# Fourth attention's first batches placed in the linear mixture's tiles, and the slot mixer's stages reordered

**Trace summary.** How to read it: one execution, slowest core, us unless ns; L and a number is a source line. 1 busy time by engine, 2 the same in 40 slices (tenths; PEclk the granted TensorE clock), 3 DMA queues, 4 the chain that set the end, 5 groups by cost and what they waited for, 6 DMA issues and landing times.

```text
span 1887.8 us, 30379 instructions
## 1 busy us (share of the span) xinstructions
PE 1638.3 (87%) x9090; PEld 1160.8 (61%) x9090; DVE 955.4 (51%) x3005; ACT 634.2 (34%) x1796; POOL 300.2 (16%) x394
## 2 busy tenths in 40 slices
PE   6899899729999899999999899799979958887776
PEld 2555555529999766666666666567755436665454
DVE  4788787422222244444443346354546546765553
ACT  3555555212332233333333242233320014442321
POOL 4545445030000300000000001000000111112000
PEclk9999999659999899999999699899988979996887
DMA  4000008059999300000000000100000030000001
GB/s 104 14 15 16 20 14 238 1 184 323 327 321 324 109 18 12 7 12 12 12 12 1 1 12 20 30 23 24 18 6 9 20 123 28 26 18 1 1 1 35
DMA packets 88417, 117.36 MB, mean 62 GB/s; under 512 B 16428, under 2 KB 80140, under 8 KB 83212
## 3 DMA queue, kind: packets, MB, share of 16 engines
q1 hardware_dynamic: 85228, 113.05, 18.8%
q0 software_dynamic: 2048, 3.29, 0.6%
q10 hardware_dynamic: 1056, 0.01, 0.0%
HBM read 104.51 MB, written 8.52 MB: 60 GB/s over the span
## 4 chain that ended last, share of the span: by engine, by line
PE 68%; issue 13%; DVE 7%; ACT 5%; DMA 3%; POOL 3%; SPq 0%; DVEq 0%; ACTq 0%; POOLq 0%
PE bank L2064 14%; PE bank L2177 7%; PE bank L2345 6%; PE bank L2150 5%; PE bank L2446 5%; PE bank L2123 4%; PE bank L2161 4%; PE bank L2207 3%; PE bank L2359 3%; PE bank L2401 3%; PE bank L2115 3%; PE bank L2417 2%; PE bank L2533 2%; DMA work<-in_F_b1c 2%; DVE work L1393 1%
## 5 line engine op out<-in xcount | busy, mean ns | idle before, releaser
L953 ACT ACTIVATE work<-bank,work 100x361 f32<-100x361 f32 (+1 forms) x272 | 158.7, 590 | 251.5 <-DVE work L1393 227.1
L2177 PEld LDWEIGHTS bank<-work 128*100 128x100 f32 x1760 | 186.8, 172 | 57.0 <-issue 29.8
L1402 DVE COPY work<-bank 128x300 f32<-128x300 f32 (+1 forms) x272 | 123.0, 489 | 184.6 <-PE bank L2161 184.0
L2177 PE MATMUL bank<-work 128*100 128x64 f32 (+1 forms) x1760 | 191.0, 260 | 12.4 <-DVE work L1402 12.4
L2345 PE MATMUL bank<-work 128*128 128x128 f32 x1280 | 151.7, 277 | 1.5 <-DMA work<-in_F_b1c 0.9
L2345 PEld LDWEIGHTS bank<-work 128*128 128x128 f32 x1280 | 149.1, 193 | 3.6 <-ACT work L1086 1.8
L1699 DVE SCALAR_TENSOR_TENSOR work<-bank,work 128x128 f32<-128x128 f32 x160 | 56.1, 350 | 180.7 <-PE bank L2345 168.1
L1393 DVE TENSOR_REDUCE work<-bank 100x1 f32<-100x361 f32 x208 | 101.9, 528 | 76.4 <-PE bank L2150 62.4
L751 POOL TENSOR_TENSOR work<-work,neg_half 100x1 f32<-100x1 f32 x96 | 53.2, 554 | 540.1 <-DVE work L1349 540.0
L2150 PE MATMUL bank<-work 64*100 64x361 f32 (+1 forms) x512 | 120.8, 549 | 1.1 <-ACT work L938 0.6
L2161 PE MATMUL bank<-ident,work 100*128 100x100 f32 x880 | 104.5, 254 | 7.3 <-ACT work L953 6.3
(11 more groups left out here) (294 smaller groups left out, 2805.4 us busy)
## 6 DMA issues: line engine op xcount, KB each, us to landing
work<-in_F_w SPq DMA_DIRECT2D x60, 1024.0 KB, 5.5
work<-in_ctxT SPq DMA_DIRECT2D x64, 135.4 KB, 2.2
work<-in_ctx SPq DMA_DIRECT2D x32, 192.0 KB, 2.5
sorted_x<-zeros SPq DMA_DIRECT2D x1, 2560.0 KB, 10.4
work<-in_F_b SPq DMA_DIRECT2D x20, 128.0 KB, 6.9
work<-sorted_x SPq DMA_DIRECT2D x20, 128.0 KB, 3.0
sorted_y<-work SPq DMA_DIRECT2D x20, 128.0 KB, 5.8
work<-in_ctx SPq DMA_DIRECT2D x32, 78.8 KB, 2.4
```

What stands on the lines that cost most here:

```text
L953: nc.scalar.activation(pr[:, 0:NK], S_bank[k][0:T, 0:NK], ACT.Exp, bias=nmax[k][0:T, :], accum_out=rsum[j][0:T, h:h + 1]).then_inc(s.exped ...
L1402: nc.vector.tensor_copy(PT[k][:, 0:CH, :], PT_bank[k][:, 0:CH * T].rearrange("p (c t) -> p c t", c=CH)).then_inc(s.probs_copied.sem, 1)
L2177: ins = nc.tensor.matmul(to, PT[k][:, c, :], values, start=(c == 0), stop=(c == CH - 1))
```

**Timings so far.**

| what | value |
|---|---|
| time, median of three runs | 1883.88 us (1882.06 to 1885.59) |
| profiled execution, its own time | 1889.61 us |
| its span in the profile | 1887.8 us |
| tensor engine busy (matmul) | 1638.3 us, 87% of the span |
| vector engine busy | 955.4 us, 51% |
| scalar engine busy | 634.2 us, 34% |
| GpSimd busy | 300.2 us, 16% |
| chain that ended last | PE 68%, issue 13%, DVE 7%, ACT 5%, DMA 3%, POOL 3% |

**Computes.**

```
x = x + jnp.tanh(g_ffn[2]) * L2_ffn(layernorm(x))      # linear mixture
x = x + jnp.tanh(g_xattn[3]) * L3_xattn(layernorm(x), ctx_768)  # fourth attention
x = x + jnp.tanh(g_ffn[3]) * L3_ffn(layernorm(x))      # slot mixer
...
def L2_ffn(x):
    vals, idx = top_k(einsum('bsd,ed->bse', x, gate_w), 2)
    w = einsum('bsk,bske->bse', softmax(vals), one_hot(idx, 8))
    return einsum('bse,bseh->bsh', w, einsum('bsd,edh->bseh', x, weight))
def L3_xattn(modality1, modality2):
    x1, x2 = layernorm(modality1, ln1_g, ln1_b), layernorm(modality2, ln2_g, ln2_b)
    q, k, v = x1 @ Wq + bq, x2 @ Wk + bk, x2 @ Wv + bv
    return einsum('bqk,bke->bqe', softmax(einsum('bqe,bke->bqk', q, k) * 256**-0.5), v) @ Wo + bo
def L3_ffn(x):
    S = broadcast(slot_init)                            # 64 slots of 256
    h = gelu(concat([x, broadcast(S.mean(1))]) @ w1 + b1)
    vals, idx = top_k((h @ w2 + b2) / (abs(tau) + 0.1), 8)
    alpha = (one_hot(idx, 64) * softmax(vals)[..., None]).sum(-2)
    si = einsum('bts,btd->bsd', alpha, x) / (alpha.sum(1) + 1e-8)
    gi, gh = si @ Wih.T + bih, S @ Whh.T + bhh
    r, z = sigmoid(gi_r + gh_r), sigmoid(gi_z + gh_z)
    n = tanh(gi_n + r * gh_n)
    S_new = (1 - z) * n + z * S
    q, k, v = S_new @ wq + bq, S_new @ wk + bk, S_new @ wv + bv
    y = layernorm(S_new + softmax(q @ k.T * 64**-0.5) @ v, ln_g, ln_b)
    return einsum('bts,bsd->btd', alpha, y @ wvp + bvp) @ wo + bo
```

**Change tried.** The fourth attention's first loads, its clearing of buffers and the norms of its first two batches are issued between the tiles of the linear mixture, and the first batch's five projection steps between the expert products of the last tile, into the two score banks. The barrier between the two phases is gone on all engines but SP, which waits for it before its loads from the fourth batch on; a norm of x waits for GpSimd's addition to its batch instead. The slot mixer's weights are loaded two at a time behind the context of each batch, where before they all stood in the queue ahead of the third batch's context. In the slot mixer the best slots are chosen for four batches at a time and not for eight, two of the four choices stand later, and the gate stages and the norm stages run one couple apart, where before each stage ran over all couples first. Buffers of the two mixtures have other places. The diff, cut to its core:

```diff
-PICKED = 2 * B // SLOT_ROUNDS + 3
+PICK_PARTS = ((0, 4), (4, 8), (8, 12), (12, B))
+PICKED = tuple(sum(2 * (hi - lo) + 3 for lo, hi in PICK_PARTS[:p + 1]) for p in range(len(PICK_PARTS)))
 
 NTOK = B * T
 TILES = -(-NTOK // P)
...
+        def step_bank(L, t, j, n):
+
+            if L == 3 and isinstance(t, int) and t == 0:
+                return S_bank[n % 2]
+            return J_bank[(j * STEPS[L] + place_of(L, t, n)) % 2]
+
...
                 if L == 3:
-                    load_slot_weights()
+                    linear_experts(lambda i: load(2, 0) if i == 8 else None)
+                    begin(sp, 6)
+                    for t in range(3, B):
+                        load(t, t % 2)
+                        load_slot_weights(2 * (t - 3), 2 * (t - 2) if t < B - 1 else len(slot_loads))
+                    return
...
-            def move_rows(s, chunks):
+            def move_rows(s, chunks, also=lambda i: None):
 
                 for i in range(TILES):
                     sp.wait_ge(s.combined, chunks * (i + 1))
                     for b, lo, hi, at_row in pieces(i):
                         sp.dma_start(YB[lo:hi, b, :], ACC[i % 2][at_row:at_row + hi - lo, :]
                                      ).then_inc((s.moved0, s.moved1)[i % 2], 16)
+                    also(i)
...
+                def while_adding(b):
+
+                    if b == 3:
+                        ctx_norm(0, 0)
+                    if b in (4, 5):
+                        x_norm(0, 0, b - 4)
+                    if b == 6:
+                        ctx_norm(1, 1)
+                    if b in (7, 8):
+                        x_norm(1, 1, b - 7)
...
-                norms(0, 0)
-                norms(1, 1)
+                if L == 3:
+                    linear_experts(while_adding)
+                else:
+                    norms(0, 0)
+                    norms(1, 1)
...
                 for b in range(B):
                     for i in range(b * T // P, ((b + 1) * T - 1) // P + 1):
                         pool.wait_ge((s.moved0, s.moved1)[i % 2], moved_by(i))
                     nc.gpsimd.tensor_tensor(X[0:T, b, :], X[0:T, b, :], YB[0:T, b, :], ALU.add).then_inc(s.resid, 1)
+                    also(b)
...
-                    if u % SLOTS_AT_ONCE == 0:
-                        act.wait_ge(s.picked, PICKED * (u // SLOTS_AT_ONCE + 1))
+                    act.wait_ge(s.picked, PICKED[[lo <= 2 * u < hi for lo, hi in PICK_PARTS].index(True)])
...
+                def behind(i, *stages):
+
+                    for k in range(SLOTS_AT_ONCE + len(stages) - 1):
+                        for d, stage in enumerate(stages):
+                            if 0 <= k - d < SLOTS_AT_ONCE:
+                                stage(SLOTS_AT_ONCE * i + k - d, k - d)
+
                 each(0, weights)
                 for i in range(SLOT_ROUNDS):
-                    each(i, pooled, rz_tanh, n_tanh, slots_copy, qk_copy, attn_exp)
+                    each(i, pooled)
+                    behind(i, rz_tanh, n_tanh)
+                    each(i, slots_copy, qk_copy, attn_exp)
...
+                    elif L == 3:
+                        wait_count(dve, mx2.resid, t + 1)
+                        apart(dve)
                     nc.vector.bn_stats(st6[j][0:T, 3, :], src).then_inc(s.ln_x.sem, 1)
...
+                def while_weighing(i):
+
+                    if i == 0:
+                        clear()
+                    if i == 4:
+                        ln_ctx_stats(0, 0)
+                    if i == 5:
+                        ln_x(0, 0, 0)
+                    if i == 6:
+                        ln_ctx_norm(0, 0)
+                        ln_x_norm(0, 0, 0)
+                        ln_x(0, 0, 1)
+                    if i == 7:
+                        ln_x_norm(0, 0, 1)
+                        ln_ctx_stats(1, 1)
+                    if i == 8:
+                        ln_x(1, 1, 0)
+                    if i == 9:
+                        ln_x_norm(1, 1, 0)
+                        ln_x(1, 1, 1)
+                    if i == 10:
+                        ln_x_norm(1, 1, 1)
+
                 def prepare(t, j):
+                    if L == 3:
+                        linear_experts(while_weighing)
+                        dve.wait_ge(loaded[6], 16 * n_loads[6])
+                        return
...
                             nc.vector.scalar_tensor_tensor(acc[0:k, :], y, GW[0:k, i, e:e + 1], acc[0:k, :], ALU.mult, ALU.add
                                                            ).then_inc(s.combined, 1)
+                    while_weighing(i)
...
+                def pick(p):
+
+                    lo, hi = PICK_PARTS[p]
+                    part, m = slice(lo, hi), hi - lo
+                    n = PICKED[p - 1] if p else 0
+                    dve.wait_ge(s.biased, lo // HB + 1)
+                    for t in range(lo, hi):
                         nc.vector.max(LV[0:T, t, :], LS[0:T, t, :]).then_inc(s.picked, 1)
...
+                biased(0)
+                pick(0)
+                pick(1)
+                biased(1)
                 each(0, alpha)
                 for i in range(SLOT_ROUNDS):
+                    each(i, pooled, alpha_copy)
                     if i == 0:
-                        pick(1)
-                    each(i, pooled, alpha_copy, rz_in, rz_done, slots_new, v_done, masked, attn_copy, y_stats, y_norm, values_done)
+                        pick(2)
+                    behind(i, rz_in, rz_done, slots_new)
+                    if i == 0:
+                        pick(3)
+                    each(i, v_done, masked, attn_copy)
+                    behind(i, y_stats, y_norm)
+                    each(i, values_done)
...
+                def first_step(n):
+
+                    if n == 0:
+                        wait_for(pe, s.cleared, 1)
+                        pe.wait_ge(loaded[6], 16 * n_loads[6])
+                    step(0, 0, n)
+
                 def prepare(t, j):
+                    if L == 3:
+                        linear_experts(first_step)
+                        return
...
                 for i in range(1, TILES):
+                    if i == TILES - 1:
+                        first_step(0)
                     for g in range(4):
                         experts(i, g)
+                        if i == TILES - 1:
+                            first_step(g + 1)
+                pe.wait_ge(s.combined, E2 * TILES)
```

More of the change, by code:

```diff
@@ L57 @@
 PLACED = 29
-WORK = 26740
+WORK = 26800
 ROUTER_AT, LOGITS_AT = 256, 456
@@ L393, in flamingo_kernel @@
         area = Area()
[L394 to L405, removed]
         TXI = area.take(TILES0, dt=I32)
@@ L436, in flamingo_kernel @@
         RX = KT[0][:, 4 * P * PAIRS[0]:4 * P * PAIRS[0] + D]
-        area.at = normed
+        Fmv, Frs = area.take(B, 2), area.take(B)
+        area.at = unused_by_3
         GX = [area.take(D) for _ in range(4)]
@@ L445, in flamingo_kernel @@
         RL = [area.take(GROUP) for _ in range(2)]
-        HS = area.take(1 + E1, NTOK)
-        area.at = mixture
+        HS = [area.take(NTOK) for _ in range(4)]
+        area.at = 0
+        HS += [area.take(NTOK) for _ in range(1 + E1 - 4)]
+        assert area.at <= unused_by_3
+        area.at = 0
         XS = area.take(B, D + 1)
@@ L562, in later_loads, with load_slot_weights @@
                         sp.dma_start(dst, src, allow_slow_non_contiguous=True).then_inc(loaded[q], 16)
-            def load_slot_weights():
-                for dst, src in slot_loads:
+            def load_slot_weights(lo, hi):
+                for dst, src in slot_loads[lo:hi]:
                     sp.dma_start(dst, src).then_inc(mx3.w_in, 16)
@@ L580, in attention @@
                 s = at[L]
-                if L != 1:
+                if L in (0, 2):
                     begin(sp, 2 * L)
+                if L == 3:
+                    begin(sp, 5)
                 if L in (0, 3):
@@ L695, in squared_experts, with linear_experts @@
                 move_rows(mx1, 1 + E1)
-            def linear_experts():
-                begin(sp, 5)
-                move_rows(mx2, E2)
+            def linear_experts(also):
+                move_rows(mx2, E2, also)
             def slot_mixer():
@@ L706, in _ @@
                     attention(p // 2)
-                else:
-                    (routed_experts, squared_experts, linear_experts, slot_mixer)[p // 2]()
+                elif p != 5:
+                    (routed_experts, squared_experts, None, slot_mixer)[p // 2]()
             begin(sp, PHASES)
@@ L737, in attention, with ctx_norm, x_norm @@
                 s = at[L]
-                if L != 1:
+                if L in (0, 2):
                     begin(pool, 2 * L)
+                def ctx_norm(t, j):
+                    wait_for(pool, s.ln_ctx, 10 * t + 7)
+                    nc.gpsimd.tensor_tensor(rs[j][:, 0:3], rs[j][:, 0:3], neg_half[:, 0:3], ALU.pow
+                                            ).then_inc(s.rstd_ctx.sem, 1)
```

(74 more changed lines are left out.)

10 lines of the change are left out of this document (5 added, 5 removed).

**Outcome.** Run time went down by 1.5%.

The changed kernel takes 1856.16 us (median of four runs, 1853.11 to 1860.49), the kernel before 1884.74 us beside it. The ratio is 0.9849 with a 95% interval of 0.9823 to 0.9875: 28.5 us off, 23.6 to 33.4. Its profiled execution took 1855.15 us with a span of 1853.3 us. Of the 34.5 us between the two spans, 3.8 us lie ahead of the changed code: the linear mixture's first transposes start at 1416.54 us before and at 1412.78 after. That is no gain of the change, as two kernels further down with the changed kernel's code up to there start them at 1410.08 and 1416.58. One run further down, the front alone, had a disturbed profiled execution (2436.62 us); neither it nor its trace is used.

What follows compares the result with a forecast made beforehand. It took the tensor engine's expert products, then 21.7 us before first scores, nearly all on the path setting the end, plus slot mixer stages one after another. Front 21 us and mixer 8: 1883.9 - 29 = 1855 us, range 1846 to 1867.

Steps and rivals of the forecast that it cites:

- Scores 16.5 us earlier: Fourth attention's first scores: of 21.7 us after the mixture, five steps and a short wait stay; scores start 16.5 us earlier.
- five steps, about 4 us, and a short wait: What stays on the tensor engine before the first scores: five projection steps, estimated at about 4 us, and a short wait.
- The inserted work is hidden: Linear mixture's tiles: the vector engine's new work, 10 us over eleven tiles, fits its idle 0.65 us four times per tile.
- The microsecond feared for clearing ahead of the second routing: Linear mixture: clearing of buffers before the second routing may cost 1 us.
- The strongest way to the other side: Tiles: norms delay combines 2.5 us in eleven tiles; added wait 0.5 us in fourteen batches; about 1890 us, slower 0.03.
- The context behind the weights, 5.5 us more: Third batch's norms, no longer held by context queued behind slot mixer weights: 19.9 us becomes about 14.5, worth 5.5 us.
- A microsecond for the added wait: Fourth attention: the wait added to each norm costs perhaps 1 us over the attention.
- Gate stages, 3 us a round: Slot mixer, gate products to last turned state, 11.2 us: interleaving couples' stages saves 3 us in each of two rounds.
- Choice by fours, 2 us of the gap ahead of the gate products: Slot mixer, gap from sums' end at 1746.00 to gate products at 1750.89: picking by fours saves about 2 us.
- Norm stages, nothing: Slot mixer: interleaving the norm stages gives nothing.

Runs made afterwards that it cites:

- the front alone: Changed kernel with the slot mixer put back to the code of before; ratio 0.9903 (0.9871 to 0.9935) to the kernel before at 1882.67 us.

**Why the prediction was right, and where its reasoning missed.**

The main cause of the 28.5 us is in the front: after the last tile of the linear mixture, the fourth attention's first batches wait neither for their norms and projections nor for the third batch's context. At the sixteenth batch's norm the changed kernel is 20.8 us ahead (264.7 and 243.9 us after the mixture's first transposes), and that needed two things at once. With the norms and projections under the tiles but the slot mixer's weights still queued ahead of the third batch's context, the kernel took 1883.2 us, as long as before, because VectorE stood 20.15 us waiting for that context. With the loads reordered alone, it took 1880.8, because the first scores were no earlier. The remaining 7 us or so are the slot mixer's; with its change alone the kernel gained 6.8 us (4.1 to 9.4), with the front alone 18.3 (12.2 to 24.3).

- **Scores 16.5 us earlier.** They start 17.9 us earlier (129.0 and 111.1 us from the mixture's start). The prediction's estimate of five steps, about 4 us, and a short wait left on TensorE held: the steps run among and behind the last products in 3.5 us, and the first scores follow them after 0.47 us. With the barrier put back on the tensor and the vector engine they start 2.9 us later, so most of it is the moved work.
- **The inserted work is hidden.** Estimated at 10 us, it is 7.6 us in the stretch of the tiles (58.02 against 50.45 us of VectorE) and 0.8 us of clearing ahead of it. TensorE was busy for all of the 87.7 us of the tiles. The microsecond feared for clearing ahead of the second routing did come on VectorE, which takes up that routing 22.8 us after the mixture's start and 22.0 before, but TensorE did not wait for it: its products of the second tile start after 21.9 us in both kernels and follow one another. The strongest way to the other side, norms that hold the combines up, is refuted by the same stretch.
- **The context behind the weights, 5.5 us more.** This is the step that was wrong in its reasoning, though not in its sum. It was added as a second term to the 16.5 us, as if the two were separate. In the changed kernel the time from the first scores to the fourth batch's norm did fall from 19.9 to 15.6 us, 4.3 of the 5.5, and with the loads reordered alone to 15.3. But the two are parallel paths to one point, the third batch's norm: work on the engines, and weights in the queue. In the kernel before they ended 2.3 us apart, so a wait of 2.34 us for the context was all that its trace showed of the second. With the first path 17.9 us shorter and the second as it was, that wait became 20.15 us. Without the new order of loads the earlier scores brought nothing (268.0 against 264.7 us at the sixteenth batch). What the trace shows of a hidden path is only what it sticks out.
- **A microsecond for the added wait.** It costs 0.13 us a batch, 1.6 us over the twelve settled ones. With the wait and no weights among the later loads a batch settled at 9.78 us, with the weights there and no wait at 9.65.
- **Gate stages, 3 us a round.** 2.9 us in both rounds: undone alone, the stretch from the gate products to the last turned state went from 18.8 to 21.7 us.
- **Choice by fours, 2 us of the gap ahead of the gate products.** From the end of the slot sums to the first gate product it is 4.9 and 4.3 us in two kernels with the old mixer and 2.5 in the five with the new: 1.8 to 2.4 us. Whether they stay in the end is not shown. With only the gate stages undone, the whole mixer took 171.3 us, against 171.6 and 174.3 with the old one; the choice was not undone by itself.
- **Norm stages, nothing.** From the first query product to the first mixed output the first round takes 26.1 and 26.3 us with the old mixer, and 26.7 to 27.3 with the norm stages interleaved; the second 26.8 and 27.0, and 26.8 to 27.3. They gain nothing and may lose up to a microsecond in the first round; they were not undone by themselves.

The sum by these readings is 20.8 and 7.3 us (171.6 and 164.3 for the mixer), 28.1; 28.5 were measured, 29 forecast. That the sum came out so close is in part luck: 1.4 us more on the scores made up for 1.2 less on the context, and the two stood or fell together, which the prediction did not say.

**What to carry to other kernels.**

Before a stage is started earlier, ask what else has to arrive for its second and third step, and when that was issued: a wait of 2 us behind a 20 us gap can be the end of another path of the same length. Two parallel paths are no sum; a change pays when it shortens both, and each half tried alone looks nearly worthless (4.4 and -3.3 us here, 20.8 together). Work laid into the waits of an engine that follows another can be free: 7.6 us of it cost the tiles nothing here, with four banks between the two engines. Running stages one item apart, where each item needs a reply from another engine, may gain or not: the gate stages gained 2.9 us a round, the norm stages nothing.

**What the runs showed of the hardware.**

With all 24 weight loads queued ahead of it, the third batch's context was first read 7.2 us after its issue; in the kernel before, the profile's median from issue to landing of all such loads was 2.5 us. The last of the weights, of 0.5 KB, took 7.1 us to land in that run and 8.1 in the kernel before, and 3.0 and 3.1 in the two traces where the weights go two at a time. The Trainium skill's page "DMA: Bandwidth & Descriptors" (section "Queues, rings and completion order") says that SP owns one ring on each of the 16 DMA engines, and that an engine takes descriptors in ring order. These traces agree: a small load waits for the bytes ahead of it.

In the changed kernel VectorE's last step of the second batch's context norm, three instructions, took 1.47 us while GpSimd added rows to x from 1525.73 to 1526.64, and 0.95 us in the run with the barrier back on the tensor and the vector engine, where the addition was over; one of the three took 0.89 us in place of 0.37. The Trainium skill's page "SBUF — State Buffer" (section "SBUF: two separate sides") says that VectorE, in a 2-port performance mode or with two SBUF inputs, and GpSimd share a pair of ports that one of them holds for a whole instruction. The 0.52 us of difference fit this; no run here shows which mode the three instructions ran in.
